# A twelve-layer transformer kernel: packed codes unpacked as whole codes in the first layer, rotated queries split a slot later, roots spread over slots

## What was changed

Unpacking moves from layer 1 to layer 0, in eight parts, two to a batch, and works on whole codes: each plane is shifted by 0 to 3 and masked to every fourth bit, the four planes are combined into words that hold eight codes, and 32 extractions take the codes out as 4 bits each. The mask constant is written as a float whose bits are 0x11111111. `WEIGHT_SLOTS` stand 6 to 8 slots earlier. In layers with rotation ScalarE's work on projected queries and keys is done one slot later than before, ahead of that slot's other items, and DVE's `rests` follow a slot later. The norm's `gather`s of later batches stand at slots -4, -3, -2 (before: -3, 0, 1), and 45 (before: 49), and `roots` is cut into four parts at slots -1 to 2 and 46 to 49.

```diff
--- before.py
+++ after.py
@@ -112,7 +112,8 @@
 
 
 FIRST_SLOT, LAG, LAST_SLOT = -6, 6, 78
-WEIGHT_SLOTS = {26: 0, 37: 1, 49: 2, 61: 3}
+CLOADS = 160
+WEIGHT_SLOTS = {18: 0, 29: 1, 42: 2, 55: 3}
 
 
 def extras(c, slot):
@@ -454,7 +455,9 @@
         views["l0a"].tmp = by_tiles(views["l0a"].ln)
         views["l3a"].qf, views["l3a"].kf, views["l3a"].tmp = (by_tiles(rotated[:, at:at + 512]) for at in (0, 512, 1024))
         idx = dq[:, 0:2048].rearrange("p (o n) -> p o n", o=4)
-        bits = dq[:, 2048:4096].bitcast(I32)
+        codes = dq[:, 2048:4096].bitcast(I32)
+        words = dq[:, 4096:5120].bitcast(I32)
+        every4 = dq[:, 5120:5121]
         dqacc = (dq[:, 4608:5120], dq[:, 4096:4608])
         dqtmp, qw = dq[:, 5120:5632], dq[:, 5632:5888].bitcast(I32)
 
@@ -684,6 +687,7 @@
             loads = [(ropes, dram["ropes"]), (rfac, dram["rfac"]), (rnum, dram["rnum"]), (gcol, dram["gnorm"]),
                      (lst.bitcast(I32), dram["starts"].partition_broadcast(P)),
                      (lut, dram["lut4"]), (qw, dram["qw"])]
+            assert 16 * (len(loads) + 3) == CLOADS
             loads += [(scl[:, m:m + 1], dram["scales"][m:m + 1].partition_broadcast(P)) for m in range(3)]
             for dst, src in loads:
                 pool.dma_start(dst, src).then_inc(S["cload"], 16)
@@ -1018,13 +1022,21 @@
                         E.sig(act.activation(xT(slot, 0)[:, :, k * P:(k + 1) * P], PS[:, bank, :].rearrange("p (k n) -> p k n", k=KT),
                                              ACT.Copy), "xh" if what == "n" else "oh")
 
+                def turns_first(what, k):
+
+                    return what == "p" and c["rope"] is not None and c["parts"][k][0] != "v"
+
                 for slot in range(FIRST_SLOT, LAST_SLOT):
                     if LAG <= slot < LAG + 64:
                         exps(slot - LAG)
                     if slot % 4 == 2 and 10 <= slot <= 70:
                         evict_values(slot - 7)
-                    for w in extras(c, slot):
-                        work(*w)
+                    for what, b, k in extras(c, slot - 1):
+                        if turns_first(what, k):
+                            work(what, b, k)
+                    for what, b, k in extras(c, slot):
+                        if not turns_first(what, k):
+                            work(what, b, k)
 
             def l1a(l):
                 E.to(l, 0, "pre")
@@ -1216,7 +1228,11 @@
                     if b:
                         E.to(l, b - 1)
                         add_res(b - 1, (4, 5), scl[:, 3:4])
+                    if l == 0:
+                        unpack(2 * b)
                     hidden(b, 1)
+                    if l == 0:
+                        unpack(2 * b + 1)
                 E.to(l, BATCH - 1)
                 add_res(BATCH - 1, (4, 5), scl[:, 3:4])
 
@@ -1234,20 +1250,35 @@
                         ln_lo((b + 1) % 2)
                     add_res(b, (2 * (b % 2), 2 * (b % 2) + 1), 0.5)
 
-            def codes(ot, part):
-
-                bits4 = bits.rearrange("p (l w s) -> p l w s", l=4, s=32)
-                words = qw[:, ot * 64:(ot + 1) * 64].rearrange("p (l w) -> p l w", l=4)
-                to = idx[:, ot, :]
-                for s in range(4 * part, 4 * part + 4):
-                    ins = dve.tensor_scalar(bits4[:, :, :, s], words, s, 1, ALU.logical_shift_right, ALU.bitwise_and)
-                E.link(ins)
-                if part == 7:
-                    E.link(dve.scalar_tensor_tensor(to, bits[:, 512:1024], 2.0, bits[:, 0:512], ALU.mult, ALU.add))
-                    E.link(dve.scalar_tensor_tensor(to, bits[:, 1024:1536], 4.0, to, ALU.mult, ALU.add))
-                    dve.scalar_tensor_tensor(to, bits[:, 1536:2048], 8.0, to, ALU.mult, ALU.add).then_inc(S["idx"], 1)
-
-                    E.wait(S["idx"], ot + 1)
+            def unpack(part):
+
+
+
+                planes = words.rearrange("p (j o l w) -> p j o l w", j=4, o=4, l=4)
+                if part == 0:
+                    E.link(dve.memset(every4, 0x911111 * 2.0 ** -116))
+                    dve.wait_ge(S["cload"], CLOADS)
+                    for j in range(4):
+                        ins = dve.tensor_scalar(words[:, j * 256:(j + 1) * 256], qw, j, None, ALU.logical_shift_right)
+                    E.link(ins)
+                    E.link(dve.tensor_tensor(words, words, every4.bitcast(I32).broadcast_to([P, 1024]), ALU.bitwise_and))
+                    return
+                if part == 1:
+                    for l_ in range(1, 4):
+                        ins = dve.tensor_scalar(planes[:, :, :, l_], planes[:, :, :, l_], l_, None, ALU.logical_shift_left)
+                    E.link(ins)
+                    for l_ in range(1, 4):
+                        E.link(dve.tensor_tensor(planes[:, :, :, 0], planes[:, :, :, 0], planes[:, :, :, l_], ALU.bitwise_or))
+                    return
+                if part < 6:
+                    by_word = codes.rearrange("p (o w s) -> p o w s", o=4, s=32)
+                    for n in range(8 * (part - 2), 8 * (part - 1)):
+                        ins = dve.tensor_scalar(by_word[:, :, :, n], planes[:, n % 4, :, 0], n // 4 * 4, 15, ALU.logical_shift_right,
+                                                ALU.bitwise_and)
+                    E.link(ins)
+                    return
+                for ot in (0, 1) if part == 6 else (2, 3):
+                    dve.tensor_copy(idx[:, ot, :], codes[:, ot * 512:(ot + 1) * 512]).then_inc(S["idx"], 1)
 
             def softmax(l):
                 c, V = SOFTMAX[LAYERS[l]], views[LAYERS[l]]
@@ -1280,12 +1311,13 @@
                         ins = dve.bn_aggr(amv[:, max(nb - 1, 0), t, :], stats[:, t, :])
                     E.link(ins)
 
-                def roots(n):
+                def roots(n, part):
 
                     v, y, a, w = (anw[:, i, 0:n, :] for i in range(4))
-                    E.link(dve.tensor_scalar(v, amv[:, 0:n, :, 1], EPS, None, ALU.add))
-                    E.link(dve.tensor_scalar(y.bitcast(I32), v.bitcast(I32), -0.5, MAGIC, ALU.mult, ALU.add))
-                    for _ in range(3):
+                    if part == 0:
+                        E.link(dve.tensor_scalar(v, amv[:, 0:n, :, 1], EPS, None, ALU.add))
+                        E.link(dve.tensor_scalar(y.bitcast(I32), v.bitcast(I32), -0.5, MAGIC, ALU.mult, ALU.add))
+                    else:
                         E.link(dve.tensor_tensor(a, y, y, ALU.mult))
                         E.link(dve.scalar_tensor_tensor(w, a, -0.5, v, ALU.mult, ALU.mult))
                         E.link(dve.scalar_tensor_tensor(y, w, 1.5, y, ALU.add, ALU.mult))
@@ -1327,6 +1359,7 @@
                         return
                     E.to(l, b)
                     E.need("qkv", k + 1)
+                    E.need("qe", k)
                     if part == "kv":
                         E.need("sd", 0)
                         E.need("lnT", -2)
@@ -1370,8 +1403,8 @@
                         E.need("out", k + 1)
                         E.sig(dve.tensor_tensor(x[:, 2 * b + k, :], PS[:, bank, :], x[:, 2 * b + k, :], ALU.add), "res")
 
-                gathers = {-3: 1, 0: 2, 1: 3, 49: 0}
-                late = {11: (1, 0), 12: (1, 1), 3: (0, 2), 4: (0, 3)}
+                gathers = {-4: 1, -3: 2, -2: 3, 45: 0}
+                late = {12: (1, 0), 13: (1, 1), 4: (0, 2), 5: (0, 3)}
                 for slot in range(FIRST_SLOT, LAST_SLOT):
                     b, i = divmod(slot, 16)
                     if 0 <= slot < 64:
@@ -1382,12 +1415,10 @@
                         work(*w)
                     if slot in gathers:
                         gather(gathers[slot])
-                    if slot in (2, 50):
-                        roots(3 if slot == 2 else 1)
+                    if -1 <= slot < 3 or 46 <= slot < 50:
+                        roots(3 if slot < 3 else 1, (slot + 1) % 47 % 4)
                     if 3 <= i < 5 and 0 <= b < BATCH:
                         norm(b, i - 3)
-                    if l == 1 and 0 <= slot < 32:
-                        codes(slot // 8, slot % 8)
 
             def l1a(l):
                 E.to(l, 0, "pre")
```

## The computation

```python
def dequant_kbit(qweight, lut, bit):
    shifts = jnp.arange(32, dtype=jnp.int32)
    idx = jnp.zeros((O, I32 * 32), dtype=jnp.int32)
    for p in range(bit):
        bits = (qweight[p][:, :, None] >> shifts & 1).reshape(O, I32 * 32)
        idx = idx | bits << p
    return jnp.take_along_axis(lut, idx, axis=1)

# rotary softmax attention (first and last softmax layer), 32 heads of 16, 4 x 256 tokens
q = _rope(q, cos, sin); k = _rope(k, cos, sin)
scores = jnp.where(mask, einsum(q, k) * SM_SCALE, finfo.min)
ctx = einsum(softmax(scores), v)

x = x + 0.5 * _L0_ffn_ref(_layernorm(x), ...)      # layer 0
x = x + _L0_attn_ref(_layernorm(x), ...)           # layer 1: softmax, rotary
x = x + 0.5 * _L0_ffn_ref(_layernorm(x), ...)      # layer 2
x = x + 0.5 * _L1_ffn_ref(_layernorm(x), ...)      # layer 3: uses the packed codes
x = x + _L1_attn_ref(_layernorm(x), ...)           # layer 4: linear attention
...                                                # layers 5, 6
x = x + _L2_attn_ref(_layernorm(x), ...)           # layer 7: softmax, no rotation
...                                                # layers 8, 9
x = x + _L3_attn_ref(_layernorm(x), ...)           # layer 10: softmax, rotary
x = x + 0.5 * _L3_ffn_ref(_layernorm(x), ...)      # layer 11
```

## Baseline

| | before |
|---|---|
| median of 3 runs | 2241.01 us (2238.17 to 2243.29) |
| the profiled execution, its own time | 2238.83 us |
| its span | 2237.0 us |
| PE busy | 1978.5 us (88%) |
| DVE busy | 1312.4 us (59%) |
| ScalarE (ACT) busy | 1030.5 us (46%) |
| GpSimd (POOL) busy | 710.1 us (32%) |
| chain that ended last | PE 65%, DVE 15%, issue 6%, ACT 5%, POOL 4%, DMA 3% |

### One profiled run, no edit

The page is one execution under the profiler, slowest core; times in us unless marked ns, Lnnn a source line. Parts: engine busy times, 40 slices in busy tenths (PEclk is TensorE's granted clock), DMA queues, the critical chain, the costliest instruction groups (busy, mean ns, idle before and its releaser), DMA issues.

```text
span 2237.0 us, 34462 instructions
## 1 busy us (share of the span) xinstructions
PE 1978.5 (88%) x13302; PEld 1565.2 (70%) x13302; DVE 1312.4 (59%) x2707; ACT 1030.5 (46%) x1835; POOL 710.1 (32%) x979
## 2 busy tenths in 40 slices
PE   3778898796799999999999999878899979899987
PEld 3655665675687788778877887656677747677765
DVE  4478765365556666666666666554656624756653
ACT  2323344351355655655556556633455534344442
POOL 5619997373013222222222222156000225000001
PEclk9867999796899999999999999989999979989998
DMA  2100000110112121211111112012000111000001
GB/s 93 39 1 2 1 2 2 35 48 19 32 38 67 38 67 43 62 48 57 48 57 48 58 48 57 19 38 67 1 2 2 36 33 38 1 2 2 2 2 38
DMA packets 45666, 72.29 MB, mean 32 GB/s; under 512 B 4768, under 2 KB 14112, under 8 KB 45504
## 3 DMA queue, kind: packets, MB, share of 16 engines
q1 hardware_dynamic: 34480, 51.65, 7.4%
q10 hardware_dynamic: 10544, 17.83, 2.8%
q0 software_dynamic: 480, 0.60, 0.1%
HBM read 67.44 MB, written 2.23 MB: 31 GB/s over the span
## 4 chain that ended last, share of the span: by engine, by line
PE 65%; DVE 15%; issue 6%; ACT 5%; POOL 4%; DMA 3%; ACTq 1%; SPq 0%; DVEq 0%; POOLq 0%
PE PS L1600 38%; PE PS L1829 4%; PE PS L1950 4%; PE PS L1811 3%; PE PS L1793 2%; PE PS L1719 2%; ACT fa L958 2%; PE PS L1775 2%; DVE small L1264 2%; PE PS L1887 2%; ACTq L1011 1%; PE PS L1958 1%; PE PS L1961 1%; PE PS L1959 1%; DVE fa L1477 1%
## 5 line engine op out<-in xcount | busy, mean ns | idle before, releaser
L1600 PE MATMUL PS<-wC,xT 128*128 128x256 f32 (+2 forms) x1776 | 303.9, 326 | 8.0 <-DVE xT L1358 4.5
L1600 PEld LDWEIGHTS PS<-wC,xT 128*128 128x128 f32 x1776 | 259.4, 199 | 34.5 <-issue 10.1
L958 ACT ACTIVATE fa<-PS 128x384 f32<-128x384 f32 (+1 forms) x384 | 181.1, 525 | 215.5 <-PE PS L1796 215.3
L1264 DVE TENSOR_REDUCE small<-PS 128x3 f32<-128x384 f32 (+1 forms) x384 | 213.4, 598 | 101.2 <-PE PS L1775 98.6
L1600 PE MATMUL PS<-wC 128*128 128x512 f32 x768 | 195.4, 410 | 7.8 <-POOL wC L803 7.8
L638 POOL CAST wC<-stage 128x512 fp32r<-128x512 f32 x97 | 62.1, 640 | 418.6 <-PE PS L1600 239.9
L1600 PEld LDWEIGHTS PS<-wC 128*128 128x128 f32 x768 | 145.9, 190 | 52.7 <-issue 23.5
L803 POOL TENSOR_TENSOR wC<-fa,wC 128x512 fp32r<-128x512 f32 x64 | 86.4, 1372 | 292.7 <-ACT wC L1068 292.7
L1600 PE MATMUL PS<-xT,wC 128*128 128x256 f32 x1152 | 150.9, 290 | 5.3 <-issue 3.3
L1600 PEld LDWEIGHTS PS<-xT,wC 128*128 128x128 f32 x1152 | 143.1, 194 | 13.1 <-issue 10.7
L1600 PE MATMUL PS<-rt,wC 128*128 128x256 f32 x1152 | 149.6, 288 | 0.0
(11 more groups left out here) (273 smaller groups left out, 3935.3 us busy)
## 6 DMA issues: line engine op xcount, KB each, us to landing
fa<-scratch_G ACTq DMA_DIRECT2D x66, 256.0 KB, 4.3
stage<-in_w_l1a_q SPq DMA_DIRECT2D x32, 256.0 KB, 3.4
stage<-in_w_l1a_g SPq DMA_DIRECT2D x32, 256.0 KB, 3.2
stage<-in_w_l1a_o SPq DMA_DIRECT2D x32, 256.0 KB, 2.9
stage<-in_w_l1a_kv SPq DMA_DIRECT2D x17, 256.0 KB, 3.1
stage<-in_w_l2a SPq DMA_DIRECT2D x12, 256.0 KB, 2.6
stage<-in_w_l3a SPq DMA_DIRECT2D x12, 256.0 KB, 2.7
x<-in_x SPq DMA_DIRECT2D x4, 512.0 KB, 10.2
```

The costliest lines, as they stand in the source:

```text
L958: E.sig(act.activation(V.pt[:, 2 * (i % 2) + j, 0:cols], PS[:, j, 0:cols], ACT.Exp, scale=c["scale"]), "pt")
L1264: E.sig(dve.tensor_reduce(nm[:, o_ % 2, 0:n, h:h + 1].rearrange("p t h -> p (t h)"), PS[:, 2 + j, 0:384 if c["causal"] else 512].rearrange ...
L1600: ins = pe.matmul(dst, a, b_, start=(i == 0), stop=(i == len(terms) - 1), skip_group_check=True)
```

## Timing with the edit

Faster: a run takes 1.5% less time than it did.

| | before | after |
|---|---|---|
| median | 2239.59 us (4 runs) | 2207.82 us (4 runs) |
| ratio, 95% interval | | 0.9854 [0.9836, 0.9872] |
| span of the profiled execution | 2237.0 us | 2207.4 us |
| DVE busy | 1312.4 us | 1299.3 us |
| PE busy | 1978.5 us (88%) | 1971.7 us (89%) |

What follows compares the result with a forecast made beforehand. The prediction took DVE to set PE's pace where the change acts, chiefly the first softmax layer's first 32 slots. Its terms, 18 + 6 + 3 - 1 - 1, gave 25 us saved: 2216 us, range 2202 to 2230.

Steps and rivals of the forecast that it cites:

- the later split: Rotary softmax layers: splitting rotated queries a slot later on ScalarE lets exponentials pass DVE's rotation; 6 us first layer, 3 last.
- 18 us from freeing DVE in slots 0 to 31: First softmax layer: without unpacking, the first 32 slots approach the later ones' pace; 18 of the 25 us difference counted.
- the unpacking in the first layer: First layer: 48 instructions, 15 to 19 us of DVE in waiting gaps; 0 to 2 us on the path, 1 counted.
- the gathers ahead of slot 0: Before slot 0: gathers lengthen three starts by about 1 us each, minus 3 against a gain of 2 later.
- the way to a slower kernel: Earlier transposes in PE's fixed order stall if GpSimd's start does not move about 42 us; near 2255 us, slower 0.03.

## Looking back

### Why the prediction was right in its total and saw half of the cause

The measured 2207.8 us (0.9854 of before) lies below the predicted 2216 and inside the range of 2202 to 2230; about 32 us were gained where 25 were forecast.

The main cause is a pair of bounds in the first softmax layer (layer 1), not one. That layer computes its first scores in 64 slots, 0 to 63, which PE goes through in a fixed order. Before the change DVE unpacked the packed codes in slots 0 to 31, which slowed those slots. At the same time GpSimd turned the codes into weights (its dequantization) in four quarters. It could start only when the first quarter of codes was unpacked (159.0 us), ran for 220.9 us with hardly a gap, and was done at 379.9 us, 0.7 us before PE took the last quarter and 5 us before the last first scores of the layer.

The change lifts both: DVE's load in the 64 slots falls from 186.9 to 150.1 us, GpSimd starts at 103.9 us, and the 64 slots shorten from 262.5 to 235.2 us, 27.3 of the 29.6 us between the two traces. What parts the bounds:

- With the unpacking left out altogether and GpSimd started at the same slot as before, the kernel took 2227.3 us, 0.9962 of before, about a fourth of the gain. Slots 0 to 31 took 123.5 us instead of 142.4; slots 32 to 63 took 132.4 instead of 120.1, with PE waiting for GpSimd by 8.1 us.
- With the whole change but GpSimd's start put back, it took 2229.1 us, 0.9977 instead of 0.9854. PE waited 26.4 us for GpSimd, and the 64 slots took 252.5 us.
- With the unpacking alone moved, which moves both bounds, it took 0.995, and with the later split of rotated projections (ScalarE's copies and DVE's remainders a slot later) on top 0.9896, where the split alone had given 0.9991.

Five traces agree: at 150 to 152 us of DVE work the 64 slots took 255.9 and 252.5 us with GpSimd late, and 244.8, 240.2 and 235.2 with it early. What GpSimd's early start would give with DVE's unpacking left in its 32 slots was not run.

Point by point:

- The prediction took 18 us from freeing DVE in slots 0 to 31, which should bring them to the pace of the later slots. That half held: with the unpacking left out they shortened by 18.9 us (from 142.4 to 123.5; the five kernels without it there took 113.8 to 127.7 us). The step that failed is the next one, that these 18 us reach the end of the layer and the kernel. GpSimd appeared only as something that might disturb DVE, and as a hazard if its start did not move. With its start left where it was, slots 32 to 63 gave 12.3 us back and the kernel gained 8.5 us, less than half of the 18. GpSimd's busy time could have told it before: 105 us in a first stretch of 147 us although it began 36 us into it, 104 us in a second of 122, and its last quarter was used two slots before the end of the scores.
- The prediction gave the later split 6 us in the first softmax layer and 3 in the last, since the exponentials then pass the wait for DVE's rotation. Those waits did fall, alone from 14.2 to 3.5 us in the first. Alone the split gave 2 us that do not stand clear (0.9991 [0.9978, 1.0004]): the last softmax layer shortened by 4.6 us, the first grew by 2.2, since PE waited longer for DVE (27.9 us instead of 20.2) and 7.8 us for GpSimd. On top of the moved unpacking the two layers shortened by 4.3 and 4.6 us, close to the 9 us forecast, and the time by about 12. So the term was sized for a kernel whose other bounds are gone.
- The prediction put 0 to 2 us of the unpacking in the first layer on the path, 1 in its sum. The whole change came to 3.2 us up to the opening of layer 1. About half lies on PE: the last 16 products of layer 0 took 5.5 us instead of 3.9, in a stretch whose granted clock was 0.70 instead of 1.00. Why the clock fell just there was not tested; with the unpacking alone moved the difference was 1.2 us. The work itself was put at 15 to 19 us, which does not follow from the 0.24 us per extraction named for it (48 times 0.24 is 11.5). It took 19.7 us, and 0.31 us per extraction.
- The prediction let the gathers ahead of slot 0 cost 3 us in three starts and give 2 back. The three starts grew by 2.4, 2.6 and 0.8 us, 5.8 in all, nearly twice the estimate, but more was given back too: in layer 7, where nothing else of the change acts, slots 0 to 63 shortened by 4.4 us. Alone, gathers and roots left the time where it was, 1.0006 [0.9989, 1.0022]. The whole change stands at 0.9854 [0.9836, 0.9872] against 0.9896 [0.9873, 0.9919] without this part; the intervals all but touch and the two were not timed side by side, so 9 us would be the reading and it is not settled.
- The prediction saw the way to a slower kernel, near 2255 us, in PE held at the earlier transposes of the dequantized quarters if GpSimd started late. It did not come about: the last quarter had 13.8 us of slack, and the unpacking in the first layer had moved GpSimd's start by 55 us. No run set the earlier transposes beside a late GpSimd, and the 2255 has no working. But the mechanism named there, PE's fixed order behind GpSimd, was near at hand in the kernel before, with 0.7 us of slack, where it was not looked for.

That the total came out is luck in part: the change also moved the bound that had not been seen, and the errors of size, too little for the rotary layers and layer 7, too little cost for the starts and the first layer, partly cancelled.

### What to carry to other kernels

An engine that runs without a gap toward a fixed hand-over is a bound even when no list of waits names it: set the time at which each of its pieces is ready beside the time at which it is taken, and see whether the slack shrinks. Where slack nears zero, a gain elsewhere turns into a wait for that engine, so move its start too, then judge the other changes; measured alone they can look worthless. And a kernel part that gains nothing alone can be worth taking once the bounds beside it are gone: here 2 us alone, about 12 on top of the moved unpacking.

### What the runs showed of the hardware

After a wait PE ran slower for a while. Windows of the kernel with GpSimd's start held back, around its wait from 308.6 to 318.3 us (stretch and length in us, busy us and instructions of PE, its weight loads, DVE, ScalarE and GpSimd, then the granted clock, the DMA share and GB/s):

```profile
298.00:308.00 10.00, 9.48 (x107) 6.72 (x99) 9.21 (x23) 4.99 (x12) 9.44 (x7) 1.00 0.01 2
308.60:318.20 9.60, 0.00 (x0) 0.00 (x0) 1.67 (x4) 0.21 (x1) 9.13 (x6) 0.69 0.00 0
318.30:320.00 1.70, 1.67 (x12) 1.11 (x16) 0.00 (x0) 0.55 (x1) 1.70 (x1) 0.50 0.00 0
320.00:325.00 5.00, 5.00 (x43) 3.71 (x36) 2.34 (x6) 1.41 (x4) 4.72 (x4) 0.75 0.01 3
325.00:335.00 10.00, 7.32 (x73) 4.91 (x72) 8.49 (x16) 5.40 (x14) 9.44 (x7) 1.00 0.00 1
```

PE was busy at a granted clock of 1.00 (2.4 GHz), idle for 9.8 us, and came back at 0.50 (1.2 GHz): one transpose of the quarter took 421 ns, where the kernel after took 272 for it. So this wait cost more than its own length: the four transposes took 1.09 us instead of 0.60. That the clock of layer 1 rose from 0.85 to 0.89 with the change is not explained by it, as with 26.4 us of such waits this execution still had 0.90 there.

A DVE addition with both inputs in SBUF that started while GpSimd ran a TENSOR_TENSOR was held. Timeline of the kernel before, DVE alone, with GpSimd idle:

```profile
115.44 0.69 DVE L1308 TENSOR_TENSOR fa<-fa 128x512 f32<-128x512 f32 x1
```

The same instruction of the kernel after, with GpSimd in its dequantization, first GpSimd, then DVE:

```profile
118.60 1.29 POOL L780 TENSOR_TENSOR dq<-dq 128x512 f32<-128x512 f32 x1
119.99 2.31 POOL L779 TENSOR_SCALAR dq<-dq,small 128x512 f32<-128x512 f32 x1
```

```profile
118.69 1.75 DVE L1340 TENSOR_TENSOR fa<-fa 128x512 f32<-128x512 f32 x1
...
121.39 0.43 DVE L1340 TENSOR_TENSOR dq<-dq,fa 128x256 f32<-128x256 f32 x1
121.73 0.68 DVE L1350 TENSOR_TENSOR fa<-fa 128x512 fp32r<-128x512 f32 x1
```

0.69 us became 1.75: the addition ended 0.55 us after GpSimd's TENSOR_TENSOR (119.89 us). That is some 1.1 of the 2.4 us by which this start grew; with GpSimd's start put back and all else as after, the start took 13.2 us instead of 14.2. The two later additions, which also read SBUF twice, started beside GpSimd's TENSOR_SCALAR and kept their times (0.43 and 0.69 us in the kernel before). The rotation's products just ahead, which read one input from PSUM, kept their 0.69 and 0.41 us. The Trainium skill, in "SBUF — State Buffer", section "Who interferes with whom", says that a DVE instruction with two SBUF inputs contends with a GpSimd instruction that reads SBUF, and one with a single SBUF input outside the two-port modes does not. The held addition and the products bear that out; the additions beside TENSOR_SCALAR, which reads SBUF too, were not slowed. So an earlier start of GpSimd is not free for DVE, but it cost little beside what it released.
